# GAT layers: eight picked chunks at irregular places in the scores, and a closing stage with stationary weights

### What does this kernel compute?

```python
xl = (x @ Wl + bl).reshape(n, H, C)
xr = (x @ Wr + br).reshape(n, H, C)
e = leaky_relu(xl[src] + xr[dst], 0.2)
logits = einsum('ehc,hc->eh', e, att)          # self loops are appended to the edges
alpha = exp(logits - max_per_dst[dst]) / (denom[dst] + 1e-16)
out = segment_sum(xl[src] * alpha[:, :, None], dst).mean(axis=1) + bias
x = batchnorm(leaky_relu(out, 0.01) + x)       # the last layer without the leaky_relu
```

### Which lines change?

In the scores, the picked chunks are 0, 2, 5, 8, 12, 16, 20 and 24: eight instead of seven, so 18 chunks of a layer are gathered instead of 19. Nine parts instead of five are picked ahead of the first chunk; for this the products get twice the room, and the first eight picks use four PSUM banks in turn. The gather of the border rows moves from behind the scatter into it. In the close, the projection by Wl keeps Wl as the weights and streams the turned features; its result is turned back in a matmul with the identity, in one instruction for a group, which also opens the sum, so the zero matmul is gone. Turning, projecting and turning back of successive groups are put one group apart, the subtraction of the scores one group ahead, and the finish of a group three groups behind. The layer's norm weights are loaded last.

```diff
-PERIOD = 4
+PICKED = (0, 2, 5, 8, 12, 16, 20, 24)
...
-    gathered = [c for c in range(C) if c % PERIOD]
-    PICKS = Q * len(range(0, C, PERIOD))
-    LEAD = Q + 1
+    gathered = [c for c in range(C) if c not in PICKED]
+    PICKS = Q * len(PICKED)
+    LEAD = 2 * Q + 1
...
-        prod = sb("prod", [128, Q, FW])
+        prod = sb("prod", [128, 2 * Q, FW])
...
             sp.wait_ge(s["rows_scattered"], 16 * BN)
             sp.wait_ge(s["border_stored"], 16)
-            for c in range(DEEP):
+            load(0)
+            load_groups(LEAD - 1)
+            load_places(LEAD - 1)
+            load_groups(LEAD)
+            load_places(LEAD)
+            load_groups(LEAD + 1)
+            for c in range(1, DEEP):
                 load(c)
...
             def pick(n, groups):
-                bank = ps_u[n][:, :, :] if n < Q else ps_p[:, :]
+                bank = ps_u[n % Q][:, :, :] if n < 2 * Q else ps_p[:, :]
...
-            for i in range(Q):
+            for i in range(2 * Q):
                 make_masks(i + 1)
                 select(i)
...
-            def add(k):
+            def project(k):
+                pe.wait_ge(s["own_copied"], 2 * k + 2)
+                after(pe, s["back_copied"], k - 1)
+                for half in range(2):
+                    for x in range(len(parts[k])):
+                        last = pe.matmul(ps_f[k % 2][32 * x:32 * x + 32, 0:PN], wo[:, half, :], own_t[k % 2][:, half, x, :],
+                                         start=(half == 0), stop=(half == 1))
+                last.then_inc(s["own_projected"], 1)
+
+            def back(k):
                 held = len(parts[k])
+                pe.wait_ge(s["back_copied"], k + 1)
                 after(pe, s["y_ready"], k - 1)
-                pe.matmul(ps_y[k % 2][:, 0:held, :], zero[:, 0:PN], zero[:, 0:held * D], start=True, stop=False)
+                pe.matmul(ps_y[k % 2][:, 0:held, :], own_f[k % 2][0:32 * held, :], m.ident[0:32 * held, 0:32 * held], start=True, stop=False)
                 for x, b in enumerate(parts[k]):
-                    pe.matmul(ps_y[k % 2][:, x, :], m.cross_t[:, b, :], edge[:, :], start=False, stop=False)
-                pe.wait_ge(s["own_copied"], k + 1)
-                for x in range(held):
-                    for half in range(2):
-                        last = pe.matmul(ps_y[k % 2][:, x, :], own_t[k % 2][:, 2 * x + half, 0:PN], wo[:, half, :],
-                                         start=False, stop=(half == 1 and x == held - 1))
-                last.then_inc(s["own_used"], 1)
+                    last = pe.matmul(ps_y[k % 2][:, x, :], m.cross_t[:, b, :], edge[:, :], start=False, stop=(x == held - 1))
+                last.then_inc(s["own_back"], 1)
...
-            for k in range(K):
-                turn(k)
-                if k >= 1:
-                    add(k - 1)
-                if k >= 2:
-                    sum_up(k - 2)
+            for k in range(K + 2):
+                if k < K:
+                    turn(k)
+                if 0 <= k - 2:
+                    back(k - 2)
+                if 0 <= k - 1 < K:
+                    project(k - 1)
...
+                if k >= 4:
+                    sum_up(k - 4)
...
             for k in range(K):
                 own_part(k)
-                if k >= 1:
-                    finish(k - 1)
-                if k == 1 and more:
+                if k + 1 < K:
+                    shift(k + 1)
+                if k >= 3:
+                    finish(k - 3)
+                if k == 2 and more:
                     make_weights(dve, g, w, s, step)
-            finish(K - 1)
+            for k in range(K - 3, K):
+                finish(k)
```

More of the change, by code:

```diff
@@ L1200, in load_groups @@
                 after(sp, s["mask_made"], (n - 1) * G1)
-                sp.dma_start(grp[n % 2][:, :], m.grp_n[PERIOD * (n // Q), n % Q, :].partition_broadcast(PN))                  .then_inc(s[f"groups_loaded{n % 2}"], 16)
+                sp.dma_start(grp[n % 2][:, :], m.grp_n[PICKED[n // Q], n % Q, :].partition_broadcast(PN))                  .then_inc(s[f"groups_loaded{n % 2}"], 16)
             def load_places(n):
-                c, q, k = PERIOD * (n // Q), n % Q, n % 2
+                c, q, k = PICKED[n // Q], n % Q, n % 2
                 after(sp, s["selected"], n - 1)
@@ L1211, in _ @@
                 load_places(n)
-            for n in range(2, LEAD + 1):
+            for n in range(2, LEAD - 1):
                 load_groups(n)
                 load_places(n)
-            load_groups(LEAD + 1)
             sp.wait_ge(s["rows_scattered"], 16 * BN)
             sp.wait_ge(s["border_stored"], 16)
-            for c in range(DEEP):
+            load(0)
[5 more added lines that the diff above has]
+            for c in range(1, DEEP):
                 load(c)
@@ L1242, in _ @@
                                                     m.h_self[:, b, :], None).then_inc(s["rows_scattered"], 16)
[L1243 to L1246, removed]
+                            if b == BN - 3:
+                                pool.wait_ge(s["wide_stored"], 16)
+                                pool.indirect_dma_start(border[:, :], None, m.wide,
+                                                        bass.IndirectOffsetOnAxis(ap=m.range_dst[:, 0:1], axis=0))\
+                                    .then_inc(s["border_rows"], 16)
                 if x >= DEEP:
@@ L1317, in take_in @@
                 last.then_inc(s["dst_turned"], 1)
-                if c % PERIOD == 0:
-                    pe.wait_ge(s["selected"], Q * (c // PERIOD + 1))
+                if c in PICKED:
+                    k = PICKED.index(c)
+                    pe.wait_ge(s["selected"], Q * (k + 1))
                     after(pe, s["src_copied"], c)
                     for q in range(Q):
-                        last = pe.matmul(ps_xs[32 * q:32 * q + 32, :, :], m.stack[:, :], prod[:, q, :], start=True, stop=True)
+                        last = pe.matmul(ps_xs[32 * q:32 * q + 32, :, :], m.stack[:, :], prod[:, Q * (k % 2) + q, :], start=True, stop=True)
                 else:
@@ L1332, in pick @@
             def pick(n, groups):
-                bank = ps_u[n][:, :, :] if n < Q else ps_p[:, :]
+                bank = ps_u[n % Q][:, :, :] if n < 2 * Q else ps_p[:, :]
                 for b in groups:
                     pe.wait_ge(s["mask_made"], n * G1 + b + 1)
-                    if b == 0 and n > Q:
-                        pe.wait_ge(s["selected"], n)
+                    if b == 0 and n >= Q:
+                        pe.wait_ge(s["selected"], n - Q + 1 if n < 2 * Q else n)
                     for v in range(3):
@@ L1346, in project @@
                     pe.wait_ge(s["dst_scanned"], c + 1)
+                if c == 0 and half == 0:
+                    pe.wait_ge(s["selected"], 2 * Q)
                 for q in range(Q):
@@ L1451, in select @@
                 dve.wait_ge(s[f"places_loaded{k}"], 16 * (i // 2 + 1))
-                if i >= Q:
-                    dve.wait_ge(s["src_turned"], PERIOD * (i // Q - 1) + 1)
+                if i >= 2 * Q:
+                    dve.wait_ge(s["src_turned"], PICKED[i // Q - 2] + 1)
                 dve.wait_ge(s["picked"], i + 1)
-                dve.scalar_tensor_tensor(prod[:, q, :], plc[k][:, :], m.place[:, 0:1],
-                                         ps_u[q][:, :, :].rearrange("p g w -> p (g w)") if i < Q else ps_p[:, :],
+                dve.scalar_tensor_tensor(prod[:, i % (2 * Q), :], plc[k][:, :], m.place[:, 0:1],
+                                         ps_u[q][:, :, :].rearrange("p g w -> p (g w)") if i < 2 * Q else ps_p[:, :],
                                          ALU.is_equal, ALU.mult).then_inc(s["selected"], 1)
@@ L1918, in gat_close_step @@
         sb, ps = st.sb, st.ps
-        s = st.sems("edge_loaded", "w_loaded", *[f"rows_gathered{k}" for k in range(K)], "zero_made", "chain", "shifted", "own_made",
-                    "own_weighed", "own_turned", "own_copied", "own_used", "y_ready", "mean_out", "squared", "var_out", "bn_var", "bn_std",
-                    "weights_loaded", "others_loaded", "lb_ready", "lb_made")
+        s = st.sems("edge_loaded", "w_loaded", "norm_loaded", *[f"rows_gathered{k}" for k in range(K)], "chain", "shifted", "own_made",
+                    "own_weighed", "own_turned", "own_copied", "own_projected", "back_copied", "own_back", "y_ready", "mean_out", "squared",
+                    "var_out", "bn_var", "bn_std", "weights_loaded", "others_loaded", "lb_ready", "lb_made")
         edge = sb("edge", [R - 1, D])
-        zero = sb("zero", [1, GB * D])
         bl = sb("bl", [PN, H * D])
@@ L1928, in gat_close_step @@
         own = [sb(f"own{k}", [PN, GB, H, D]) for k in range(2)]
-        own_t = [sb(f"own_t{k}", [128, 2 * GB, 128]) for k in range(2)]
+        own_t = [sb(f"own_t{k}", [128, 2, GB, PN]) for k in range(2)]
+        own_f = [sb(f"own_f{k}", [128, PN]) for k in range(2)]
```

(82 more changed lines are left out.)

### What does the profiler show before the change?

How to read it: one execution, slowest core, us unless ns; L and a number is a source line. 1 busy time by engine, 2 the same in 40 slices (tenths; PEclk the granted TensorE clock), 3 DMA queues, 4 the chain that set the end, 5 groups by cost and what they waited for, 6 DMA issues and landing times. The chain is left out here.

```text
span 5191.9 us, 73027 instructions
## 1 busy us (share of the span) xinstructions
PE 3899.5 (75%) x27248; PEld 1909.1 (37%) x27248; DVE 2795.2 (54%) x5661; ACT 1042.3 (20%) x1792; POOL 3117.0 (60%) x3079
## 2 busy tenths in 40 slices
PE   4597368857668857678847649999689598597795
PEld 3243234422434422434422413333334344344343
DVE  8354345557435557445557357888555354354453
ACT  0022023333223333123333102111100000000000
POOL 7776167735367735367735367666167676476674
PEclk9798579979689979689979669999899799698896
DMA  4243134429324428334429222222033233232341
GB/s 143 55 99 75 21 55 73 74 46 210 77 55 75 72 54 209 70 58 73 72 58 212 58 45 49 50 47 45 17 96 100 56 97 82 54 97 68 85 104 32
DMA packets 720855, 404.73 MB, mean 78 GB/s; under 512 B 522053, under 2 KB 614316, under 8 KB 718972
## 3 DMA queue, kind: packets, MB, share of 16 engines
q1 hardware_dynamic: 627250, 350.20, 28.0%
q0 software_dynamic: 90208, 47.12, 7.1%
q10 hardware_dynamic: 3050, 2.81, 0.2%
HBM read 286.72 MB, written 105.43 MB: 76 GB/s over the span
## 5 line engine op out<-in xcount | busy, mean ns | idle before, releaser
L2726 PE MATMUL tag_hop_ps_p<-tag_hop_mask,tag_pick_table 125*128 125x512 bf16 x4368 | 983.5, 381 | 152.4 <-DVE tag_hop_mask L2665 152.4
L2642 POOL DMA_INDIRECT tag_hop_rows<-node_table,src_ids x832 | 857.0, 1030 | 361.1 <-issue 262.4
L1250 POOL DMA_INDIRECT gat_scores_rows<-node_table,src_ids x912 | 867.7, 951 | 298.1 <-issue 276.4
L2726 PEld LDWEIGHTS tag_hop_ps_p<-tag_hop_mask,tag_pick_table 125*128 125x128 bf16 x4368 | 425.0, 98 | 672.9 <-issue 203.1
L1904 POOL TENSOR_TENSOR gat_messages_weighted<-gat_messages_wide,gat_messages_values 128x512 f32<-128x512 f32 x234 | 294.1, 1274 | 463.3 <-ACT gat_messages_wide L1868 463.2
L2249 POOL DMA_INDIRECT equi_edges_rows<-node_table,src_ids x416 | 409.9, 985 | 181.1 <-issue 123.4
L1267 ACT ACTIVATE gat_scores_bent<-gat_scores_ps_u,gat_bsum 128x512 f32<-128x512 f32 x624 | 378.0, 688 | 425.7 <-PE gat_scores_ps_u L1352 425.7
L2447 DVE TENSOR_TENSOR equi_edges_prod<-equi_edges_ps_g,equi_edges_hidden 128x1024 f32<-128x1024 f32 x312 | 366.3, 1217 | 113.6 <-PE equi_edges_ps_g L2363 110.0
L1339 PE MATMUL gat_scores_ps_p<-gat_scores_mask,gat_scores_table 125*128 125x512 bf16 x1512 | 358.4, 386 | 0.0
L1818 DVE TENSOR_TENSOR gat_messages_weighted<-gat_messages_ps_a,gat_messages_values 128x512 f32<-128x512 f32 x390 | 253.4, 683 | 167.5 <-PE gat_messages_ps_a L1760 163.3
L1455 DVE SCALAR_TENSOR_TENSOR gat_scores_prod<-gat_scores_plc,pick_place,gat_scores_ps_p 128x512 f32<-128x512 bf16 x72 | 53.9, 748 | 476.5 <-PE gat_scores_ps_p L1339 382.7
(11 more groups left out here) (533 smaller groups left out, 6030.9 us busy)
## 6 DMA issues: line engine op xcount, KB each, us to landing
gat_messages_values<-gat_values SPq DMA_DIRECT2D x312, 256.0 KB
tag_hop_plc<-place_natural SPq DMA_DIRECT2D x52, 512.0 KB
sums_dram<-tag_hop_ob SPq DMA_DIRECT2D x104, 256.0 KB
tag_hop_grp<-group_natural SPq DMA_DIRECT2D x52, 500.0 KB
gat_sums<-gat_messages_ob SPq DMA_DIRECT2D x78, 320.0 KB
gat_scores_starts<-starts_dram SPq DMA_DIRECT2D x78, 256.0 KB
gat_values<-gat_scores_xs SPq DMA_DIRECT2D x78, 256.0 KB
gat_scores_rows<-node_table,src_ids POOLq DMA_INDIRECT x912
```

The costliest lines, as they stand in the source:

```text
L1250: pool.indirect_dma_start(rows[x % DEEP][:, r, :], None, m.table, bass.IndirectOffsetOnAxis(ap=m.src[:, c * T + r:c * T + r + 1], axis=0))\
L2642: pool.indirect_dma_start(rows[i % 2][:, r, :], None, m.table, bass.IndirectOffsetOnAxis(ap=m.src[:, 2 * i * T + r:2 * i * T + r + 1], axi ...
L2726: last = pe.matmul(ps_p[:, q, :], table[:, v, b * 128:(b + 1) * 128], mask[b][:, q, :], start=(b == 0 and v == 0), stop=(b == G1 - 1 and v ...
```

### How fast was the old version?

| What | Value |
|---|---|
| median of 3 runs | 5183.53 us (5180.06 to 5191.65) |
| the profiled execution | 5193.64 us, span 5191.9 us |
| busy, whole span | PE 75%, DVE 54%, ACT 20%, POOL 60% |
| granted TensorE clock, mean | 0.853 of full speed |
| scores of layer 0, 666 to 1110 us | PE 369.25 us busy, POOL 315.13, granted clock 0.90 |
| close of layer 0, 1351 to 1450 us (its end and the start of the next) | PE 61.74 us busy, DVE 35.40, POOL 24.96, granted clock 0.51 |
| closing stage, layer 0: first load issued, reduction of the means | 1351.47 us, 1434.59 us |
| closing stage, layer 0: turns of two groups in a row start | 1392.92 us, 1403.67 us |
| closing stage, layer 0: last of the 25 row gathers starts | 1383.24 us |

### What did the forecast say?

The prediction took GpSimd's gathers to bound the scores and a serial chain of groups to bound the close. 5183.5 - 60 (gathers) - 72 (close) = 5051 us; with some clock rise 5047 us, range 5018 to 5080.

### Faster or slower?

Faster: a run takes 2.7% less time than it did.

The changed kernel takes 5045.25 us, median of 4 runs (5041.86 to 5051.64); the kernel before took 5187.59 us beside it (4 runs). The ratio is 0.9726, with a 95% interval of 0.9705 to 0.9747: 2.7% faster. The profiled execution took 5044.72 us, its span is 5043.0 us against 5191.9.

The account below looks back on a forecast made before the run.

Parts of the forecast that it names:

- GpSimd's gathers set the end of the scores, 1.25 us each, 60 us for 48 of them: Scores: GpSimd's back-to-back gathers set the end; 48 fewer over three layers, at 1.25 us each, save 60 us.
- The first chunk would start at most some 3 us later: Front of the scores: four added picks per layer delay the first chunk by at most some 3 us, covered by later slack.
- Overlapped groups go at the pace of TensorE's own work, about 6 us instead of 10.75: Closing stage: groups of four blocks overlap, so TensorE's own work sets about 6 us a group instead of a 10.75 us chain.
- The projection about 1 us, the return about 0.8: Closing stage, TensorE per group: projection with four 32-column results side by side about 1 us, return about 0.8 us.
- 24 us a layer in the close, up to 32 if the clock rises: Closing stage: 24 us saved a layer, 72 in three; with a risen clock, rows' arrival limits it to some 32 a layer.
- six groups at 4.7 us less 4 us for the deeper drain: Closing stage, per layer: six full groups save 4.7 us each, 28 us, less about 4 us for the longer pipeline's drain.
- The slow way out, an early front that delays everything by 18 us and a close that gains nothing, 5235 us: Scores front and close: picks delay the first chunk 18 us, TensorE never catches up; about 5235 us; chance of slower 0.03.

### Why was the prediction right?

The main cause of the 142 us: in the three closing stages TensorE's groups no longer stand in one serial chain, and their projection is shorter, 85.2 us together by the stage times; and the scores lose 48 of 912 gathers on GpSimd, 59.9 us by the stage times. The prediction of 5047 us held (measured 5045.25, range given 5018 to 5080), in the main for the reasons it gave, with sizes that were off in both directions. That it is within 2 us is partly luck: it forecast a gain of 136.5 us from 5183.5 us, and the gain was 142.3 us from a median of 5187.59.

- *GpSimd's gathers set the end of the scores, 1.25 us each, 60 us for 48 of them.* Right. The three scores stages became 59.9 us shorter. With only the list of picked chunks put back to seven, the kernel took 5116.71 us, 71.5 us more, and TensorE and its weight loads waited 299.1 us for gathered rows instead of 121.1. Of these 71.5 us the gathers are some 57 (the last one ends 422 us after a scores stage opens instead of 403); the others lie in the end of the scores, at a lower granted clock, and in the closing stages, where TensorE was busy 116.4 us instead of 108.3 with the same instructions.
- *The first chunk would start at most some 3 us later.* Wrong as a size, without cost. From the store of the node table to the first turn of target rows it was 68.5 us before (666.64 to 735.10) and is 81.8 after (667.45 to 749.24), 13.3 us more. The load of the ninth pick's groups stands in its queue behind the wait for the scattered rows, so VectorE's masks for it waited for that load, and TensorE then ran the pick in 7.53 us at a mean granted clock of 0.61, where the eight picks ahead of it took 36.42 us, 4.6 us each, with 1.00 granted from 700 to 730 us. In the timeline of the front after:

```profile
738.94 2.13 DVE L1455 TENSOR_SCALAR gat_scores_mask<-gat_scores_grp,pick_groups 125x512 bf16<-125x512 f16 x7 [11.65 <-DMA gat_scores_grp<-group_natural]
...
741.88 7.53 PE L1346 MATMUL gat_scores_ps_p<-gat_scores_mask,gat_scores_table 125*128 125x512 bf16 x21 [11.10 <-DVE gat_scores_prod L1464]
...
749.24 0.60 PE L1322 MATMUL gat_scores_ps_xd<-ident,gat_scores_starts 128*128 128x128 f32 x4
```

  The slack took it, as was said for the 3 us: a chunk takes TensorE 11.9 us, while the rows of a gathered one take GpSimd 20 us. By 991 us TensorE was waiting 8 us for rows again. GpSimd never stood still for it: behind the scatter its gathered chunks start 20.0 to 20.4 us apart in all three layers, before and after, so the last starts 395 us after the first before and 376 us after.
- *Overlapped groups go at the pace of TensorE's own work, about 6 us instead of 10.75.* Right in size: 5.67 us in layer 0. That TensorE alone sets it holds for the later groups of layers 0 and 1. In the early groups there, and in nearly all of layer 2, VectorE waited up to 3.6 us a group for the gathered sums, which arrive about every 5.6 us (5.64 in layer 2); the prediction had this limit only for a risen clock. Neither half of the change to the close reaches this pace by itself. With the overlap and the old projection a group took 8.02 us and the kernel 5084.12 us; with the new projection in the old order 9.01 us and 5103.92 us, and there VectorE still waited 6.08 us a group.
- *The projection about 1 us, the return about 0.8.* Right: 1.06 and 0.64 us for a group, where 3.57 and 0.79 us of projection and zero matmul stood. Before, 16 weight loads of 125 columns took 332 ns each for 32 columns of work; after, the 32 columns of Wl are loaded in 152 ns (medians of the two traces) and 125 columns stream past. The weight loads of one group's projection, before and after:

```profile
1407.77 3.43 PEld L2000 LDWEIGHTS gat_close_ps_y<-gat_close_wl_own,gat_close_own_t 128*125 128x125 f32 x16
```

```profile
1368.16 0.62 PEld L2019 LDWEIGHTS gat_close_ps_f<-gat_close_own_t,gat_close_wl_own 128*32 128x32 f32 x16
```

  The Trainium skill, in "TensorEngine Tiling (Array Packing)", section "When to Use Tiling", gives this swap: with 32 columns on the streaming side, exchange the stationary and the streaming operand and place four such products side by side. This case's trace agrees: 3.57 us became 1.06.
- *24 us a layer in the close, up to 32 if the clock rises.* Somewhat small: 26.8, 33.9 and 24.5 us in the three layers, 85.2 against 72. At the low clock the total was right, through two terms that cancel. It was six groups at 4.7 us less 4 us for the deeper drain. With seven picked chunks and the same closing stage, layer 0 stayed at 0.52 and its close was 23.9 us shorter than before (92.4 to 68.5): its first to last turn shrank by 24.5 us instead of 28, since the first two turns lie 2.8 us apart before and 2.95 us there, and the drain behind the last turn grew by 0.6 us only. The rest is the clock, and layer 1 shows it. Its granted clock was 0.61 and the same turn of eight took 1.93 us, then 1.02:

```profile
2085.33 1.93 PE L2010 MATMUL gat_close_ps_t<-ident,gat_close_own 125*128 125x125 f32 x8 [5.89 <-DVE gat_close_own L2084]
...
2090.42 1.93 PE L2010 MATMUL gat_close_ps_t<-ident,gat_close_own 125*128 125x125 f32 x8
...
2094.50 1.02 PE L2010 MATMUL gat_close_ps_t<-ident,gat_close_own 125*128 125x125 f32 x8
```

  The granted clock was 0.50 from 2085.3 to 2092 us and 1.00 from 2092.5 to 2101; ahead of the rise TensorE had been busy 6.67 of 6.70 us, the groups following each other without a wait from 2085.33 on. In layers 0 and 2 the mean was 0.53: the lower level of 1.2 GHz but for a few microseconds (0.95 from 1371.9 to 1375.5 us in layer 0). The overlap alone gave 46.6 us in the close (280.1 to 233.5) and the new projection alone 28.9 us (280.1 to 251.2); together they gave 85.2, 9.7 more than the sum. With seven picked chunks the same closing stage gave 77.5 us (280.1 to 202.6), only 2.0 more than the sum. So the two halves nearly add, and most of the 9.7 us is not a gain of combining them but differs from run to run. Its likely cause is the clock, which was 0.50 to 0.52 in all closing stages of the two halves; that it is the whole of it was not shown.
- *The slow way out, an early front that delays everything by 18 us and a close that gains nothing, 5235 us.* The delay came, at 13 us, but not the loss, since TensorE caught up with the gathers.
- The softmax and messages together became 6.3 us shorter, most of it in layer 1 (4.5 us). Nothing in them was changed and the prediction had nothing for it. With the scores alone changed they took 680.9 us and with the new projection in the old order 686.2, against 684.4 before, so this is within what they move by themselves.

### What carries over to other kernels?

Where a stage has a slow feeder that works back to back, count its items: its time is the number times the spacing, and work that goes to an engine with slack is free until that engine's own pace is reached, even where it starts late. Where a loop is one chain over three engines, shortening a link gives about that link (10.75 to 9.01 us a group here), and overlapping gives the pace of the busiest engine (8.02 us); both together gave 5.67 us, and their gains nearly added. After that, look for the next limit: here the sums of a group arrive every 5.64 us, so a still shorter projection would gain little in layer 2 (an estimate from these two spacings; no run tried it). For a matmul with few streaming columns, see whether the operands can change sides; here the weight loads filled 3.43 of the projection's 3.57 us before.

### What did the runs show of the hardware?

The closing stages of the three layers, with nearly the same instructions, ran at a mean granted clock of 0.53, 0.61 and 0.53, and the clock rose at different places in the stage: in layer 1 between 2090 and 2093 us, and then held to the end of the groups; in layer 0 the crosses of a group took 1.89 us at 1366.34, 1.05 us at 1374.53 and 1.88 us again at 1377.56. In this stage the difference was 6 us of busy time for TensorE alone (38.24 and 32.33 us in layers 0 and 1, with 244 matmuls in each). A busy TensorE did not always bring the higher clock: with seven picked chunks the same closing stage of layer 0 kept TensorE's matmuls busy for all of the 26.5 us from 1386.5 to 1413 us, and the granted clock stayed at 0.50. Why it rose in the one run and not in the other is open.
